# Graph attention and graph convolution on 8192 nodes: adjacency quadrants of 512 columns by a whole turn, with rows renumbered in groups of 256

**Profiler page.** One profiled execution on the slowest core, in us unless ns is written; L12 is line 12 of the kernel. 1 busy time (PEld: TensorE's weight loads), 2 busy tenths in 40 slices (PEclk: granted clock), 3 DMA queues, 4 the chain that ended last, 5 costly groups with the idle time before them and its releaser, 6 DMA issues.

```text
span 1754.4 us, 35898 instructions
## 1 busy us (share of the span) xinstructions
PE 1703.8 (97%) x11311; PEld 1467.1 (84%) x11311; DVE 1283.3 (73%) x1775; ACT 1089.4 (62%) x1889; POOL 544.1 (31%) x522
## 2 busy tenths in 40 slices
PE   8899899999999999999999998999999999999998
PEld 5689898988988889898898887888677788888886
DVE  8679788888898898888888886888666543533534
ACT  5555566677666776666766665673655655555554
POOL 0000054444534445444453443345444200000000
PEclk9999999999999999999999999999999999999999
DMA  9999999999999999999999999996533344453430
GB/s 234 279 353 368 324 311 306 299 331 296 310 312 311 301 298 319 303 289 333 295 307 316 290 300 269 294 264 273 221 125 147 134 168 192 156 203 143 167 143 24
DMA packets 316753, 452.23 MB, mean 258 GB/s; under 512 B 21072, under 2 KB 291616, under 8 KB 298912
## 3 DMA queue, kind: packets, MB, share of 16 engines
q1 hardware_dynamic: 164928, 228.63, 44.0%
q10 hardware_dynamic: 144944, 203.58, 39.0%
q0 software_dynamic: 6832, 19.41, 3.4%
HBM read 364.46 MB, written 87.07 MB: 257 GB/s over the span
## 4 chain that ended last, share of the span: by engine, by line
PE 76%; DMA 6%; SPq 5%; ACTq 4%; ACT 3%; DVE 3%; issue 2%; POOL 1%; DVEq 0%; POOLq 0%
PE ot_ps L820 37%; PE ot_ps L877 13%; PE mt_ps L877 13%; PE hw_ps L789 11%; SPq L295 4%; ACTq L295 3%; DMA xt<-in_x_dram 3%; ACT wh_mask L529 2%; DMA maskT_d<-mt 2%; DVE p_sb L1009 1%; PE h_ps L784 1%; DMA adj_sb<-in_adj_dram 1%; ACT prod L595 1%; SPq L310 1%; POOL prod L406 1%
## 5 line engine op out<-in xcount | busy, mean ns | idle before, releaser
L820 PEld LDWEIGHTS ot_ps<-wh_mask,p_sb 128*128 128x128 f32 x8192 | 942.6, 193 | 85.0 <-issue 70.2
L820 PE MATMUL ot_ps<-wh_mask,p_sb 128*128 (+1 forms) x8192 | 952.6, 276 | 23.7 <-DVE p_sb L1009 19.0
L1009 DVE SCALAR_TENSOR_TENSOR p_sb<-zb,qcol,mt 128x1024 f32<-128x1024 uint8 (+1 forms) x512 | 730.9, 1444 | 25.4 <-DVE mt L933 10.0
L529 ACT ACTIVATE wh_mask<-adj_sb 128x2048 uint8<-128x2048 f32 x256 | 485.4, 1921 | 72.0 <-issue 46.3
L406 POOL TENSOR_TENSOR prod<-prod 128x1024 f32<-128x1024 f32 (+2 forms) x192 | 334.6, 1743 | 579.7 <-ACT prod L595 554.2
L1057 DVE CAST mask<-adj_sb 128x1024 fp32r<-128x1024 uint8 x272 | 204.0, 757 | 244.4 <-PE mt_ps L877 242.7
L622 ACT ACTIVATE mask<-adj_sb 128x1024 fp32r<-128x1024 uint8 x240 | 255.2, 1064 | 173.7 <-PE ot_ps L877 173.6
L595 ACT ACTIVATE prod<-hw_ps,node 128x128 f32<-128x128 f32 x1024 | 278.8, 383 | 114.8 <-PE hw_ps L789 113.6
L877 PE MATMUL mt_ps<-mask,msgs 128*128 128x512 f32 x1024 | 282.7, 398 | 2.0 <-DVE prod L1081 1.0
L877 PE MATMUL ot_ps<-mask,msgs 128*128 128x512 f32 x1024 | 274.8, 390 | 1.0 <-DVE mask L1057 0.5
L789 PE MATMUL hw_ps<-wcat,hT 128*128 128x512 f32 x512 | 242.4, 596 | 0.0
(11 more groups left out here) (108 smaller groups left out, 573.0 us busy)
## 6 DMA issues: line engine op xcount, KB each, us to landing
adj_sb<-in_adj_dram SPq DMA_DIRECT2D x536, 256.0 KB, 7.5
adj_sb<-in_adj_dram ACTq DMA_DIRECT2D x488, 256.0 KB, 9.0
maskT_d<-mt ACTq DMA_DIRECT2D x64, 1024.0 KB, 10.6
adj_sb<-maskT_d SPq DMA_DIRECT2D x32, 2048.0 KB, 7.6
keep_d<-keep POOLq DMA_DIRECT2D x64, 128.0 KB, 6.0
p_sb<-keep_d SPq DMA_DIRECT2D x4, 2048.0 KB, 12.1
msg_d<-msg POOLq DMA_DIRECT2D x56, 128.0 KB, 5.8
msgs<-msg_d SPq DMA_DIRECT2D x7, 1024.0 KB, 8.8
```

What stands on the lines that cost most here:

```text
L529: ins = act.activation(m8[:, q // 2, 2 * (q % 2) + part, :], adj_sb[:, q, part * T * COLS:(part + 1) * T * COLS], ACT.Copy, scale=EDGE)
L820: ins = pe.matmul(ot_ps[h][:, (t - t0) * ROW:(t - t0 + 1) * ROW], p_sb[:, r, t * P:(t + 1) * P], rows, start=begin and t == t0, stop=end a ...
L1009: dve.scalar_tensor_tensor(p_sb[:, r, :], zbf[:, bass.ds((ib % 2) * BLK, BLK)], qcol[:, bass.ds(tile + b_, 1)], mtb[:, p, k // 2, :, 2 * ( ...
```

**Old kernel.**

| | before |
|---|---|
| median of 3 runs | 1776.56 us (1780.85, 1751.53, 1776.56) |
| profiled execution, its own time | 1756.11 us, span 1754.4 us |
| mean granted TensorE clock | 0.993 of full speed |
| PE (TensorE matmul) busy | 1703.8 us, 97% |
| DVE (VectorE) busy | 1283.3 us, 73% |
| ACT (ScalarE) busy | 1089.4 us, 62% |
| DMA | 316753 packets, 452.23 MB, 258 GB/s; 291616 packets of 512 B to 2 KB |
| issues `adj_sb<-in_adj_dram` | SPq x536 and ACTq x488, 256.0 KB each |

**Computes.**

```python
h = jnp.maximum(_layernorm(x, axis=-1), 0.0)
# layer 0: attention over the graph
Wh = h @ W
f1 = Wh @ a1
f2 = Wh @ a2
e = jax.nn.leaky_relu(f1 + f2.T, negative_slope=ALPHA)
scores = jnp.where(adj > 0, e, NEG_INF)
x = x + jax.nn.relu(jax.nn.softmax(scores, axis=-1) @ Wh)
# layer 1: convolution over the graph
h = jnp.maximum(_layernorm(x, axis=-1), 0.0)
node = h @ W1
hw = jnp.einsum('nc,kcf->nkf', h, W2)
y = jnp.einsum('nk,nkf->nf', node, hw)
out = x + jax.nn.relu(adj @ y + node @ b)
```

**Change tried.** The block rows are no longer 1024 neighbouring rows. Rows are counted in groups of 256 (32 partitions by 8 rows), and block row `ib` takes four groups two apart: `group(ib, c)`. `x` and the output are addressed in the same way, in four transfers of 32 partitions each. A slot `c` of `adj_sb` now holds one group with both column blocks of the turn: 2048 columns, of which each quadrant of 32 partitions takes 512, in runs of 2 KB. A quadrant transfer is 512 KB. The cast takes half of a slot, `h` being the column block, and each slot's two halves have semaphores of their own; the slot is free when its second half is cast. The parameters are loaded by GpSimd's queue, half of the first `x` load goes to ScalarE's queue, `W2` is loaded in the second turn's place, and the first 20 matmuls on zeros become 4 of those and 16 float32 ones.

```diff
     COLS = BLK // A
-    adj_v = adj.rearrange("(i c r t) n -> i c r t n", c=A, r=SQ, t=T)
-    x_v = x.rearrange("(i p t) f -> i p t f", p=P, t=T)
-    out_v = out.rearrange("(i p t) f -> i p t f", p=P, t=T)
+    GR = SQ * T
+    adj_v = adj.rearrange("(g r t) n -> g r t n", r=SQ, t=T)
+    x_v = x.rearrange("(g r t) f -> g r t f", r=SQ, t=T)
+    out_v = out.rearrange("(g r t) f -> g r t f", r=SQ, t=T)
+    assert GR == COLS and IT * 2 * A == N // GR
...
+    def group(ib, c):
...
+        return ib // 2 * (2 * A) + ib % 2 + 2 * c
...
-        adj_sb = sb("adj_sb", [P, 4, HT * BLK])
+        adj_sb = sb("adj_sb", [P, A, HT * BLK])
         wh_mask = sb("wh_mask", [P, NT * (D + 2) + BLK * T // 2])
...
+        adj_halves = adj_sb[:, :, :].rearrange("p c (t h n) -> p c t h n", t=T, h=2)
         masks = adj_sb[:, :, :].rearrange("p s n -> p (s n)").bitcast(U8)\
...
         zb_in = sem("zb_in")
-        adj_in = [sem(f"adj_in{q}") for q in range(4)]
-        adj_cast = [sem(f"adj_cast{q}") for q in range(4)]
+        adj_in = [sem(f"adj_in{c}") for c in range(A)]
+        adj_cast = [[sem(f"adj_cast{h}{c}") for c in range(A)] for h in range(2)]
         squared = sem("squared")
...
-        def load_quadrants(eng, ib, jg, p, h, quadrants):
-            q = 2 * p + h
-            for part in range(2):
-                for a in quadrants:
-                    eng.dma_start(adj_sb[a * SQ:(a + 1) * SQ, q, part * T * COLS:(part + 1) * T * COLS]
-                                  .rearrange("r (t n) -> r t n", n=COLS),
-                                  adj_v[bass.ds(ib, 1), 2 * h + part, :, :,
-                                        bass.ds((2 * jg + p) * BLK + a * COLS, COLS)]
-                                  .rearrange("i r t n -> (i r) t n")).then_inc(adj_in[q], 16)
+        def load_quadrants(eng, ib, jg, c, quadrants):
+            for a in quadrants:
+                eng.dma_start(adj_sb[a * SQ:(a + 1) * SQ, c, :].rearrange("r (t n) -> r t n", n=2 * COLS),
+                              adj_v[bass.ds(group(ib, c), 1), :, :, bass.ds(jg * 2 * BLK + a * 2 * COLS, 2 * COLS)]
+                              .rearrange("g r t n -> (g r) t n")).then_inc(adj_in[c], 16)
...
-            def load_adj(ib, jg, p, h):
-                alone = isinstance(ib, int) and ib == 0 and isinstance(jg, int) and 2 * jg + p < 3
-                load_quadrants(sp, ib, jg, p, h, (0, 2, 1, 3) if alone else (0, 1))
+            def load_adj(i, ib, jg, c):
+                alone = isinstance(i, int) and i * A + c < A + 2
+                load_quadrants(sp, ib, jg, c, (0, 2, 1, 3) if alone else (0, 1))
             for i in range(NB):
-                sp.dma_start(wh[:, i * T:(i + 1) * T, :], x_v[i]).then_inc(x_in[i], 16)
-            for h in range(2):
-                load_adj(0, 0, 0, h)
-            sp.dma_start(wcat[:, 0:K * D].rearrange("c (k f) -> c k f", f=D),
-                         W2.rearrange("k c f -> c k f")).then_inc(w2_in, 16)
...
+                for c in range(HT // 2):
+                    sp.dma_start(wh[c * SQ:(c + 1) * SQ, i * T:(i + 1) * T, :], x_v[group(i, c)])\
+                      .then_inc(x_in[i], 16)
+            for c in range(A):
+                load_adj(0, 0, 0, c)
             def turn(i, ib, jg, finish, last):
-                for p in range(2):
-                    for h in range(2):
-                        q = 2 * p + h
-                        if not (isinstance(i, int) and i == 0 and p == 0):
-                            sp.wait_ge(adj_cast[q], i)
-                            load_adj(ib, jg, p, h)
+                if isinstance(i, int) and i == 0:
+                    return
+                for c in range(A):
+                    sp.wait_ge(adj_cast[1][c], i)
+                    load_adj(i, ib, jg, c)
+                    if isinstance(i, int) and i == 1 and c == 1:
+                        sp.dma_start(wcat[:, 0:K * D].rearrange("c (k f) -> c k f", f=D),
+                                     W2.rearrange("k c f -> c k f")).then_inc(w2_in, 16)
...
-            for q in range(4):
-                sp.wait_ge(adj_cast[q], NB * IT)
+            for c in range(A):
+                sp.wait_ge(adj_cast[1][c], NB * IT)
             for p in range(2):
...
             pool.memset(eps[:, :], EPS).then_inc(consts, 1)
+            pool.memset(mask32[:, 0, 0, 0:P + HB].bitcast(FP32), 0.0).then_inc(consts, 1)
+            pool.dma_start(w_sb[:, :], W).then_inc(par_in, 16)
+            pool.dma_start(a12[:, 0:1], a1).then_inc(par_in, 16)
+            pool.dma_start(a12[:, 1:2], a2).then_inc(par_in, 16)
+            pool.dma_start(b_sb[:, :], b).then_inc(par_in, 16)
+            pool.dma_start(wcat[:, K * D:K * D + K], W1).then_inc(par_in, 16)
             pool.wait_ge(consts, 4)
...
         def _(act):
-            act.dma_start(w_sb[:, :], W).then_inc(par_in, 16)
-            act.dma_start(a12[:, 0:1], a1).then_inc(par_in, 16)
-            act.dma_start(a12[:, 1:2], a2).then_inc(par_in, 16)
-            act.dma_start(b_sb[:, :], b).then_inc(par_in, 16)
-            act.dma_start(wcat[:, K * D:K * D + K], W1).then_inc(par_in, 16)
+            for i in range(NB):
+                for c in range(HT // 2, A):
+                    act.dma_start(wh[c * SQ:(c + 1) * SQ, i * T:(i + 1) * T, :], x_v[group(i, c)])\
+                       .then_inc(x_in[i], 16)
             act.sem_inc(node_copied, 1)
...
-            act.sem_inc(out_stored, 32)
+            act.sem_inc(out_stored, 128)
             def deviation(i):
...
-            def load_upper(i, q):
+            def load_upper(i, c):
                 if isinstance(i, int) and i >= NB * IT:
                     return
-                act.wait_ge(adj_cast[q], i)
-                load_quadrants(act, i // IT, i % IT, q // 2, q % 2, (2, 3))
...
-            def cast(q, part, count, squared_before):
...
-                act.wait_ge(adj_in[q], 16 * 2 * A * count)
+                act.wait_ge(adj_cast[1][c], i)
+                load_quadrants(act, i // IT, i % IT, c, (2, 3))
...
+            def cast(c, h, count, squared_before):
...
+                act.wait_ge(adj_in[c], 16 * A * count)
                 act.wait_ge(squared, squared_before)
-                ins = act.activation(m8[:, q // 2, 2 * (q % 2) + part, :],
-                                     adj_sb[:, q, part * T * COLS:(part + 1) * T * COLS], ACT.Copy, scale=EDGE)
-                if part == 1:
-                    ins.then_inc(adj_cast[q], 1)
+                act.activation(m8[:, h, c, :].rearrange("p (t n) -> p t n", n=COLS), adj_halves[:, c, :, h, :],
+                               ACT.Copy, scale=EDGE).then_inc(adj_cast[h][c], 1)
...
                 take_wh(i)
-                if i >= 3:
-                    cast((i - 3) // 2, (i - 3) % 2, 1, 0)
+                if i >= 2:
+                    cast(*((0, 0), (0, 1), (1, 0), (2, 0), (3, 0), (1, 1))[i - 2], 1, 0)
             act.activation(std[:, :], eps[:, :], ACT.Exp)
...
                 act.wait_ge(mv_done, T * pb + 1)
-                act.dma_start(xt[:, :, :], x_v[bass.ds(pb, 1)].rearrange("i p t f -> (i p) t f")).then_inc(xt_in, 16)
+                for c in range(A):
+                    act.dma_start(xt[c * SQ:(c + 1) * SQ, :, :], x_v[bass.ds(group(pb, c), 1)]
+                                  .rearrange("g r t f -> (g r) t f")).then_inc(xt_in, 16)
...
                     n = 2 * i + p
+                    sums_wait = not finish and ends_block(jg) and p == 1
                     for k in range(C):
-                        if k == 1:
-                            if isinstance(i, int) and i == 0 and p == 0:
-                                load_upper(1, 2)
-                            load_upper(i + 1 + p, 3 - 2 * p)
-                        if k == 3:
+                        if k == 2:
                             load_upper(i + 2, 2 * p)
+                        if k == 3 and not sums_wait:
+                            load_upper(i + 2, 2 * p + 1)
                         if k == 0:
...
                             copy_sums(ib)
-                        ahead = None if last else lambda: cast(2 * p, 1, i + 2, A * n + A)
+                        ahead = None if last else lambda: cast(2 * p + 1, 0, i + 2, 2 * A * i + 2 * p + 2)
                         if finish:
...
                         if isinstance(i, int) and i == 0 and p == 0 and k == 0:
-                            for part in range(2):
-                                cast(3, part, 1, 0)
-                        elif k == 0:
-                            if not (last and p == 1):
-                                cast(3 if p == 0 else 1, 1, i + 1 + p, A * n)
-                        if k == 1 and not last:
-                            cast(2 * p, 0, i + 2, A * n + A)
-                        sums_wait = not finish and ends_block(jg) and p == 1
+                            cast(3, 1, 1, 0)
+                            for c in range(2, A):
+                                load_upper(1, c)
```

(33 more changed lines are left out.)

**After the run.** Run time went up by 0.63%.

The kernel after takes 1762.73 us (median of 42 runs, 1760.01 to 1769.07), the kernel before 1762.12 us (median of 42 runs, 1739.18 to 1811.8). The ratio is 1.0063, 95% interval [1.0052, 1.0075]: no change within 2%, and a small one to the slower side. The ratios in this text compare with those runs of the kernel before that lie within 1.5% of its fastest, about 1752 us in the median; its longer runs are called long. Two things hide in the equal medians. The long runs are gone (22 of 42 runs of before take over 1757 us), and the floor has risen: 20 of 42 runs of before are shorter than 1756 us, none of after is shorter than 1760 us.

The account below looks back on a forecast made before the run. TensorE was taken to bound the long middle (busy 199.08 of 200 us). From 1756.1 us, 19 us (about half of 38.5 us lost elsewhere) came off, giving 1737 us; 3 us kept for late landings made 1740 us, range 1722 to 1769 us.

Parts of the forecast that it names:

- half of 38.5 us: TensorE's idle time and lowered clock outside the long middle: about half of 38.5 us should go, 19 us off 1756.1.
- three stretches: 50 to 110, 110 to 300 and 900 to 1100 us: TensorE idle 11.4, 7.3 and 8.4 us, clock costing 3.6, 3.8, 4.0.
- the wait for a whole first turn: Setup: first block needs 8.4 MB instead of 4.2 MB, costing 17.8 us; with nothing gained elsewhere 1794 us.
- the further x issues: Three more issues for each x load and each output store, held to be off the path mostly; no time given.
- TensorE sets the pace in the long middle, so cheaper transfers bring nothing there: Attention stage, 300 to 500 us: TensorE busy 199.08 of 200 us at full clock, so cheaper transfers gain nothing.
- The long runs of the kernel before are late landings, which fewer packets remove: Other runs of before, 20 to 25 us longer, read as late landings; fewer packets remove most, 3 us kept.

Follow-up runs that it names:

- two variants of the changed kernel: Kernel after with W2 loaded right behind the first turn's quadrant transfers: 1765.15 us; kernel after with the first turn's upper quadrants loaded by GpSimd's queue: 1772.01 us.

**Why the prediction was wrong.**

Forecast were 1740 us, 1722 to 1769 us, and faster by over 2% as the likeliest by a little. The time, 1762.73 us, is inside the range; the direction was wrong: against the runs of the kernel before of about 1752 us it is 0.6% slower. That the time fell inside the range is in part luck, as two effects of about 140 and 150 us, of which the forecast had neither, nearly cancelled.

**The step that failed.** The forecast took off 19 us, half of 38.5 us that TensorE lost to idle time and lowered clock in three stretches, and put what the change adds at nothing: the wait for a whole first turn was named but left out of the sum, and the further x issues were called off the path mostly. The gain came only in small part (7.2 us more TensorE time in two of the three stretches, and 6.1 us less in the third), and what was put at nothing cost 5.4 us by the end of the first block row and about 6 us for the x loads.

**Main cause of the outcome.** The change has two halves that cancel. The larger transfers halve ScalarE's issues, and the new order of slots puts all that are left into ScalarE's serial chain, where the old order hid half of them beside the products. With the new order kept and each transfer cut back into two of 1 KB runs, the kernel took 1903.1 us. So the larger transfers, with half as many packets and issues, are worth 140 us in the new order, and the new order with its setup would have cost 151 us against about 1752 us of the kernel before. The traces show where: two groups of issues in a half turn, 2.9 and 2.8 us with the small transfers, 1.3 us each with the large ones. With the small ones TensorE waits 107.8 us for ScalarE's relu, with the large ones 8.4 us. ScalarE's chain is then 20.4 us or about 17.4 us (an estimate, the first less 3.0 us), against 18.1 us of TensorE's own work. Once below 18.1 us, little more can be gained: TensorE set the pace of the middle in the kernel before (busy 199.08 of 200 us) and is busy 1704.6 us in all now, 1703.8 us then.

**"TensorE sets the pace in the long middle, so cheaper transfers bring nothing there": right**, and it is the reason that there is no gain. What it left out is that the change could lose there. At the end of each block row the x rows for the residual take four issues, 1.9 us of ScalarE's queue in its chain, where one of 0.38 us stood beside a cast. With seven of the eight x loads left out the kernel took 1756.8 us, 6.0 us less, and the third to the sixth block row 146.7 to 146.9 us each, close to the 146.0 to 146.9 us of the kernel before (147.7 to 148.6 us with all x loads). So the x issues were not off the path.

**"Half of 38.5 us of idle time and clock, 19 us, should go": wrong.** The forecast named three stretches. From 900 to 1100 us TensorE is busy 196.7 instead of 191.6 us, from 110 to 300 us 184.8 instead of 182.7 us. From 50 to 110 us it lost 6.1 us more, and another 3.3 us ahead of that, and the first block row ends at 198.6 us instead of 193.2 us. The second block row is 5.9 us longer than before (154.7 against 148.8 us), with the later x loads or without. At its start TensorE waits 4.5 us behind a VectorE step that waits 5.7 us for the first x rows to land (1.9 us at that place before); the rest of these 5.9 us is not explained.

**"A first block that needs 8.4 MB costs 17.8 us in the setup": right in kind, too large, and not in the sum.** The first attention matmul came 18.6 us late, but 10.4 us of that was TensorE waiting for `W2`, which the prediction hadn't seen. With `W2` loaded early 8.3 us were left, the measure of the setup; ScalarE's waits for adjacency there are 8.1 us, 3.4 us before. An earlier start alone bought nothing: with `W2` early the first block row ended 2.1 us later than with it late, as TensorE waited 7.1 us behind a mask store that landed late, and the kernel took 1765.2 us. With `W2` late in the kernel before, the start came 28.9 us late and the block row ended 14.9 us late. Where nothing else is late TensorE needs 115 to 116 us for the block row (115.1, 115.9 and 116.1 us in three kernels that start at 93.0, 82.7 and 89.6 us). The kernels that start earlier have waits in it, so part of a late start is made up: of 18.6 us 5.4 us were left. The end of the block row agrees with the total better than the start: it came 2.1 and 7.0 us later in two variants of the changed kernel, and their times were 2.4 and 9.3 us longer.

**"The long runs of the kernel before are late landings, which fewer packets remove": they are gone, the cause isn't shown.** The times are 1760 to 1769 us against 1739 to 1812 us. With the small transfers in the new order all runs lie within 10 us as well, so fewer packets aren't needed for that, though ScalarE's chain sets the pace there and may hide other delays. The profile of the kernel before has one late stretch, its seventh block row with 157.0 us, and this is no late landing of adjacency. The chain passes there through ScalarE's four issues ahead of the square root, which take 3.7 to 3.9 us instead of 3.0 us and make half turns of 19.05 us instead of 18.15 us, and then through the one x issue of 6.22 us. A usual group (first two lines) and a late one, from the timeline of ScalarE:

```profile
621.65 3.01 ACTq L295 DMA_DIRECT2D adj_sb<-in_adj_dram  x4
624.78 0.29 ACT L577 ACTIVATE std<-mv,eps 128x1 f32<-128x1 f32 x1 [3.29 <-issue]
...
1045.57 3.81 ACTq L295 DMA_DIRECT2D adj_sb<-in_adj_dram  x4
1049.50 0.29 ACT L577 ACTIVATE std<-mv,eps 128x1 f32<-128x1 f32 x1 [4.17 <-issue]
```

Whether the long runs are more of this isn't known, as none of them was profiled. With the four issues put behind that square root in the kernel before, every run was long (1784 to 1807 us), but there the chain passes through the stores of `keep_d`, so this is another delay and names no cause either. The forecast also read the runs of before one-sidedly: of its three runs two are 20 to 25 us longer than the profiled one, the third (1751.53 us) is 4.6 us shorter. The median of 1776.56 us was a chance of the long runs; with 42 runs it is 1762.12 us. The time to beat was thus 14 us lower than the forecast held it to be.

The profiled execution of after is 11.3 us behind that of before at the end of the second block row and loses 6.8 us more in the four that follow; 8.9 us come back where the kernel before had its late stretch. Between the medians lie about 11 us. The x loads account for 6 us of them; the rest is less than the first two block rows lose in the profile, as the kernel before has late stretches of its own against it, and no run divides it further.

**What to carry to other kernels.**

Before counting packets, add up the chain of the engine that issues the transfers: an issue that waits for the instruction right ahead of it costs its whole length (here 0.6 to 0.75 us), the same issue can run beside other work where what it waits for is long done. That is read from the timelines; moving issues has its own price, as ScalarE's first pair of issues put to the end of its quarter turn cost 16 us. Larger transfers help only until that chain is shorter than the work of the engine that sets the pace. And judge a late start of a stage by where the stage ends: an earlier start buys nothing if the next late transfer takes it back.

**What the runs showed of the hardware that wasn't expected.**

- With only SyncE's queue at work on the adjacency, 2 KB runs moved no more than 1 KB runs: 223 to 224 GB/s from 20 to 60 us in after, 232 to 242 GB/s with 1 KB runs in the new order, 235 to 255 GB/s in before. With both queues on it the order isn't settled: from 100 to 140 us after reached 378 and 383 GB/s, 1 KB runs in the new order 356 and 370 GB/s, before 365 and 354 GB/s, but from 140 to 180 us after reached 351 and 367 GB/s and before 379 and 365 GB/s.
- One transfer of 512 KB over 128 partitions for the x rows came too late by 54.7 us in 6 waits, where four of 128 KB landed in 10.0 us in the median. In before one transfer of 512 KB with a plain source took 15.5 us; whether the number of transfers or the source pattern counts is not shown.
- GpSimd's additions of 128x256 took 757 ns in before and 1773 ns in after (means from 300 to 900 us), though nothing in them had changed; they now run at another point of VectorE's work. The Trainium skill, "SBUF — State Buffer", section "SBUF: two separate sides", says that a VectorE instruction with two SBUF inputs and a GpSimd instruction that reads SBUF hold a shared port pair in turn, each for a whole instruction. The longer additions agree with it; no run here isolates it.
- Putting four issues of ScalarE (2.9 us) behind one square root of 0.3 us instead of ahead of it slowed the kernel before by 35 us, from about 1752 us.
